# Two-layer gated cross-block kernel (Mamba, experts, Mamba, gated MLP): D * u of layer 1 scaled by ScalarE and transposed by TensorE, and a factor moved into a square root

## What was changed

1. Expert stage: after the GELU and copy of up product 1 of each round, ACT multiplies `u` in place by D (`d_times_u1`), once POOL's `q1` of the unit is done. PE waits for that, and instead of the 4 matmuls against D's diagonal it transposes the scaled `u` with 4 transposes against the identity.
2. The diagonal matrices of layer 1's D are no longer made.
3. Layer 0: `256 / sqrt(v + eps)` is made as `1 / sqrt(v / 256^2 + eps / 256^2)`: scale and bias of the square root change, DVE's multiplication by 256 goes, and a constant is set at the start.
4. Layer 0, batch 0: POOL builds the diagonal matrices of the chunks in `BY_PE` in another order of the program: 2 ahead, then one ahead of `times_c` of each of the steps 0, 1, 2, 3; before, they stood ahead of steps 1, 2, 4, 5.

```diff
@@ sum_chunk (PE)
-                pe.wait_ge(pt_in1[u % 2], 16 * (u // 2) + 16)
-                if u == 0:
-                    pe.wait_ge(diag_ready, 1)
+                pe.wait_ge(du1_done, u + 1)
                 for t in range(TT):
-                    mm(bk[:, t * P:t * P + P], pt[:, u % 2, 0, t * P:t * P + P], diagD[:, u % ET, :],
-                       start=(t == 0), stop=True, skip_group_check=True)
+                    mm(bk[:, t * P:t * P + P], pt[:, u % 2, 0, t * P:t * P + P], ident[:, :],
+                       is_transpose=True, start=(t == 0), stop=True, skip_group_check=True)
@@ scalar
-        def std_of(stats, n, dst, src, done):
+        def std_of(stats, n, dst, src, done, scaled=False):
             act.wait_ge(stats, n)
-            A(dst, src[:, :, 1], ACT.Sqrt, bias=epsc[:, 0:1]).then_inc(done, 1)
+            A(dst, src[:, :, 1], ACT.Sqrt, bias=(epsx if scaled else epsc)[:, 0:1], scale=1 / S_X ** 2 if scaled else 1.0).then_inc(done, 1)
...
+        def d_times_u1(u):
+            act.wait_ge(q1_ready, u + 1)
+            A(pt[:, u % 2, 0, :], pt[:, u % 2, 0, :], ACT.Identity, scale=par[1][:, u % ET, P_D:P_D + 1]).then_inc(du1_done, 1)
...
                         gelu(w, k, g, f)
+                        if g == 0 and f == 1:
+                            d_times_u1(w)
@@ vector
+        V.memset(epsx[:, :], EPS / S_X ** 2)
...
             own.link(V.reciprocal(rstd[:, :], rstd[:, :]))
-            own.link(V.tensor_scalar(rstd[:, :], rstd[:, :], S_X, None, ALU.mult))
...
-        for et in range(ET):
-            ins = V.tensor_scalar(diagD[:, et, :], ident[:, :], par[1][:, et, P_D:P_D + 1], None, ALU.mult)
-        ins.then_inc(diag_ready, 1)
@@ gpsimd
-        diag(0, 0)
-        diag(0, 1)
+        diag(0, BY_PE[0])
+        diag(0, BY_PE[1])
         make_q0(0)
...
-            if b == 0 and s + 2 in BY_PE:
-                diag(0, s + 2)
+            if b == 0 and s + 2 < len(BY_PE):
+                diag(0, BY_PE[s + 2])
             times_c(m)
```

More of the change, by code:

```diff
@@ L117, in build @@
     epsc = sb("epsc", [P, 1])
+    epsx = sb("epsx", [P, 1])
     onec = sb("onec", [P, 1])
@@ L168, in build @@
     y1s = yt[:, 0, :]
-    diagD = yt[:, 1, :].rearrange("p (e m) -> p e m", e=ET)
     half = lambda o, n: pool[:, o:o + n // 2].bitcast(F16)
@@ L232, in build @@
     dA1_zero = sem("dA1_zero")
-    diag_ready = sem("diag_ready")
+    du1_done = sem("du1_done")
     y_out_ready = sem("y_out_ready")
@@ L1251, in beside @@
                 if b:
-                    std_of(stats1, b, rstd[:, :], mv, std1)
+                    std_of(stats1, b, rstd[:, :], mv, std1, True)
                 copy_xd(j1)
@@ L1327, in _ @@
         hadamard_hi(31)
-        std_of(stats1, NB, rstd[:, :], mv, std1)
+        std_of(stats1, NB, rstd[:, :], mv, std1, True)
         act.wait_ge(inv1, NB)
```

## What the kernel has to compute

```python
x = x + tanh(g_xattn[0]) * mamba0(ctx, layernorm(x))   # layer 0
x = x + tanh(g_ffn[0])   * experts(layernorm(x))       # top 2 of 8 experts, chosen over all tokens
x = x + tanh(g_xattn[1]) * mamba1(ctx, layernorm(x))   # layer 1
x = x + tanh(g_ffn[1])   * mlp(layernorm(x))           # silu(x W1) * (x W3), Hadamard, W2
```

```python
state = state * exp(delta * A) + (delta * u) * B
y = sum_over_states(state * C) + D * u     # D: one number per channel
out = y * silu(z)
```

## The kernel as it stood

| | |
|---|---|
| median of 3 runs (lowest to highest) | 1994.09 us (1992.37 to 1994.21) |
| the profiled execution's own time | 1993.08 us |
| its span, first to last instruction | 1991.3 us |
| mean granted clock of PE | 0.956 |

### Profiler output for the unedited kernel

The page is one execution under the profiler, slowest core; times in us unless marked ns, Lnnn a source line. Parts: engine busy times, 40 slices in busy tenths (PEclk is TensorE's granted clock), DMA queues, the critical chain, the costliest instruction groups (busy, mean ns, idle before and its releaser), DMA issues. The chain is left out here.

```text
span 1991.3 us, 25623 instructions
## 1 busy us (share of the span) xinstructions
PE 1828.7 (92%) x9810; PEld 1071.0 (54%) x9810; DVE 1501.6 (75%) x1421; ACT 1074.5 (54%) x1445; POOL 854.8 (43%) x406
## 2 busy tenths in 40 slices
PE   5898898997984899999999999999749999999999
PEld 3676676666674455555555555555434444444444
DVE  5788989989985799999999999999765445432333
ACT  6787787888873555555555555555333322221222
POOL 2688688687692355555445545545300000000000
PEclk8999999999996899999999999999869999999999
DMA  5115216216116511431162115222120121021111
GB/s 196 38 47 189 75 38 224 75 38 230 28 53 236 210 59 59 158 134 59 59 232 102 59 59 213 83 65 74 69 94 12 64 85 63 22 84 64 63 63 42
DMA packets 93789, 189.96 MB, mean 95 GB/s; under 512 B 11122, under 2 KB 27762, under 8 KB 89586
## 3 DMA queue, kind: packets, MB, share of 16 engines
q1 hardware_dynamic: 93682, 188.52, 27.5%
HBM read 156.52 MB, written 31.98 MB: 95 GB/s over the span
## 5 line engine op out<-in xcount | busy, mean ns | idle before, releaser
L909 PE MATMUL ps<-pool 128*128 128x512 f16 x3840 | 854.8, 380 | 23.0 <-DVE pool L1790 19.0
L909 PEld LDWEIGHTS ps<-pool 128*128 128x128 f16 x3840 | 376.5, 98 | 450.1 <-issue 24.4
L2075 POOL TENSOR_TENSOR sc<-sc,bc 128x1024 f32<-128x1024 f32 x128 | 301.9, 2358 | 383.8 <-DVE pool L1803 261.1
L1569 DVE TENSOR_TENSOR_SCAN sc<-sc,ps 128x1024 f32<-128x1024 f32 x128 | 291.6, 2281 | 59.2 <-PE ps L737 42.7
L1961 POOL TENSOR_TENSOR sc<-sc,bc 128x1024 f32<-128x1024 f32 x128 | 306.6, 2408 | 45.2 <-DVE sc L1569 27.9
L1785 DVE TENSOR_TENSOR_SCAN sc<-sc,ps 128x1024 f32<-128x1024 f32 x128 | 292.1, 2282 | 4.3
L1355 ACT ACTIVATE sc<-pt,negA 128x511 f32<-128x511 f32 x256 | 163.8, 710 | 163.5 <-DVE sc L1785 150.6
L711 PEld LDWEIGHTS ps<-bc,x_sb 128*128 128x128 f32 x1536 | 193.8, 204 | 47.9 <-issue 20.1
L711 PE MATMUL ps<-bc,x_sb 128*128 128x128 f32 x1536 | 203.8, 289 | 16.7 <-DVE sc L1569 12.2
L1778 DVE TENSOR_TENSOR ps<-pt,bc 128x1024 f32<-128x1024 f32 x128 | 185.2, 1447 | 5.2 <-DMA x_sb<-z 1.9
L1450 ACT ACTIVATE bc<-ps 128x512 f32<-128x512 f32 x64 | 38.2, 597 | 275.4 <-PE ps L909 275.3
(11 more groups left out here) (160 smaller groups left out, 2088.3 us busy)
## 6 DMA issues: line engine op xcount, KB each, us to landing
pool<-in_w SPq DMA_DIRECT2D x33, 1024.0 KB, 5.5
bc<-bc SPq DMA_DIRECT2D x32, 1024.0 KB, 9.2
bc<-bc SPq DMA_DIRECT2D x40, 512.0 KB, 6.4
pool<-in_W1T SPq DMA_DIRECT2D x9, 1024.0 KB, 7.4
bc<-in_W3T SPq DMA_DIRECT2D x9, 1024.0 KB, 9.6
pt<-prep SPq DMA_DIRECT2D x16, 512.0 KB, 6.2
pool<-w2h SPq DMA_DIRECT2D x16, 512.0 KB, 4.9
pool<-in_inw SPq DMA_DIRECT2D x8, 512.0 KB, 4.6
```

Source lines behind the costliest of these rows:

```text
L909: ins = mm(out, wt[a], tok[b], start=(first and m == 0), stop=(last_k and m == 2))
L1569: V.tensor_tensor_scan(flat(h0[:, m % NH]), flat(dA0[:, m % ND]), ps[:, o:o + 2 * L], 0.0, ALU.mult, ALU.add).then_inc(scan_done, 1)
L2075: ins = G.tensor_tensor(h, h, bc[:, 1, NS * c:NS * c + NS, :], ALU.mult)
```

## On the chip

New time over old: 0.9916, so faster.

The changed kernel takes 1976.79 us (median of 4 runs, 1973.42 to 1979.62), the kernel before 1993.36 beside it (4 runs, 1992.37 to 1994.21): a ratio of 0.9916, 95% interval 0.9898 to 0.9935. That is 16.6 us less, give or take 3.7; the forecast was 13.1 less, and the time lies at the low edge of its range, 1976 to 1988. Measured a second time, the ratio is 0.9909 (0.9888 to 0.9930).

What follows compares the result with a forecast made beforehand. PE bounds the expert stage, a chain through several engines layer 0. The terms 7.4 + 3.0 + 2.8 + 0.2 = 13.4 us take the median from 1994.09 to 1980.7, rounded to 1981 us; range 1976 to 1988.

Steps and rivals of the forecast that it cites:

- D * u by transposes, 16 rounds: Expert stage, PE: 4 transposes replace D's diagonal matmuls, 0.43 for 0.89 us a round; -7.4 us, bounds 0 and -10.7.
- scaling on ACT: Expert stage: 0.80 us of new work fits ACT's idle time ahead of the third GELU, 0.4 us to spare; cost 0.
- diagonals of layer 1's D: Before the barrier: dropping their 0.87 us gains nothing, as SP releases the barrier later; 0.87 if its DMAs were there first.
- POOL's order in batch 0: Layer 0: chunk 3's diagonal built in POOL's idle time, scan of step 3 at 50.8 for 53.78; -3.0 us, bounds 0 and -3.8.
- the multiplication by 256, three places: Layer 0, batches 1 to 3: DVE gains 2.3 us each, PE's idle time limits it; -2.8 us, bounds 0 and -6.9.
- the same in the tail: Tail: the chain is serial, so DVE's dropped multiplication by 256 takes 0.17 us with a gap off the time; -0.2 us.
- the factor of four: Expert stage: transpose mode four times faster for fp32, run 0.89 to 0.22 us, saving 10.7 us; used only as a bound.
- the clock fall: Rival, expert stage: PE's clock falls at the run of 12 transposes behind up product 5; 69 us more, 2050; chance 0.02.
- next on DVE is the softplus chain; its inputs are older: Batch 0, behind scan 3: DVE's chain at 55.99 us has its inputs already, so the 3.0 us gain carries on.
- the side that I had set against itself: Batch 0: chunk 7's diagonal moves from step 5 to step 3, step 3's sum later, step 5's earlier; counted as cancelling.
- PE can move no further than these: Layer 0, batches 1 to 3: PE's waits of 0.57, 0.57 and 1.66 us cap the gain from dropping the multiplication by 256.
- all of DVE's time in layer 0 counts: Rival: 7.4 + 3.8 + 6.9 + 0.2 = 18.3 us less, 1976 us; chance 0.06.

Runs made afterwards that it cites:

- the part alone: Kernel before with only ACT's scaling of u by D and PE's transposes, no diagonals of layer 1's D, layer 0 unchanged: ratio 0.9954, 9.2 us less.
- the extra work on ACT: Changed kernel with 4 or 6 more operations like the scaling on ACT per round, results unread: 0.9931 with 4, 1.0036 with 6, against the kernel before.
- the part left out (PE): Changed kernel without the 4 transposes of the scaled u, so y lacks D * u: ratio 0.9883 to the kernel before; expert stage 6.9 us shorter.
- the kernel in which POOL waits: Kernel before, multiplication by 256 kept; POOL's subtraction at step 16 of each batch also waits for DVE's q * B of step 18: 0.9987, 2.6 us less.
- the one with all but the order: Changed kernel without POOL's new order of diagonals in batch 0: ratio 0.9904 to the kernel before, 19.1 us less, median 1974.76 us.

## Looking back

### Why the forecast held in sign and range, and where a size was off

The terms of the sum against the traces:

| term | forecast | measured |
|---|---|---|
| D * u by transposes, 16 rounds | -7.4 | -7.2 (-6.9 alone) |
| scaling on ACT | 0, covered | 0, with 3.3 us to spare |
| diagonals of layer 1's D | 0 | 0 |
| POOL's order in batch 0 | -3.0 | -2.1 to -2.4 |
| the multiplication by 256, three places | -2.8 | -6.9 to -7.0 |
| the same in the tail | -0.2 | -0.2 |
| lost between scans 52 and 76 | not in the sum | +2.4 |
| sum | -13.4 | -14.0 to -14.4 |

The time itself came out 16.6 to 18.1 us shorter in the two measurements. So the traces' terms come nearer to the forecast's sum than the times do, by luck in part: a term 4.2 too small, one that brought nothing in the end, and a surplus that no run explains.

**Expert stage: right in its mechanism and its size.** Run, round (47.55), scaling (0.71 for 0.80), DVE's wait (0.84 for 0.85) and the barrier came as priced, and the part alone, the extra work on ACT and the part left out (PE) agree. By the factor of four that the Trainium skill gives for the transpose mode ("TensorE: Matmul & The Clock Gate", Terms) the stage would have become shorter by an estimated 10.7 us; the trace has a factor of two, 0.89 to 0.44 us. Neither did the clock fall over the 12 transposes in a row, the granted clock over 640 us being 1.00. The cover for the scaling was reckoned at 0.4 us and is 3.3: the third GELU can come late without lengthening the round, as 4 extra operations left it at 47.53 us.

**POOL's order: right in its place, wrong in what is late next.** The step that failed is "next on DVE is the softplus chain; its inputs are older", costed at the durations of before. Arriving 3 us earlier, the two operations met POOL's diagonals and products and grew from 2.99 to 5.80 us: 2.8 of the 3.0 were given back at once. What came in their place was the side that I had set against itself: chunk 7's diagonal is ready earlier, and PE and DVE no longer wait ahead of scan 7, 2.2 us. That the size came near was luck. And in the whole change the 2.4 us are lost again in batch 1, which no step of the forecast had: it took the order's gain as kept once batch 0 was through.

**The multiplication by 256: mis-sized by 4.2 us.** At the three places the forecast's rule, that the gain is PE's idle time and not DVE's 2.3 us, held: 0.57, 0.57 and 1.66 forecast, 0.6, 0.5 to 0.6 and 1.8 measured. What failed is the step "PE can move no further than these". It stopped the reckoning at the first idle time and took every duration behind it as fixed. A shift of a few tenths of a microsecond there was enough to bring DVE from 0.10 us behind POOL to 0.18 us ahead at step 18, and this turned 3.36 us into 1.21, in batches 1 and 2. POOL pays in DVE's place (3.23 for 2.37) out of idle time. The rival "all of DVE's time in layer 0 counts" had the right size, 6.9, by the wrong way: DVE's 2.3 us at a place were not what came off, and the kernel in which POOL waits shows the 2.1 without them.

### What to carry to other kernels

Where two engines block each other for whole operations, price a pair by who starts first, and look through the trace behind an edit for pairs that start within some tenths of a microsecond of each other: an edit that moves one side flips them, and a wait on the engine that has idle time fixes the order of that pair. Then look at the pairs behind it again: here one gained 2.1 us twice, and in the same trace another lost 4.0. A wait that is removed moves the work behind it next to other work, so the durations of that work are to be priced anew from the rows of its new neighbours. In a stage in which one engine is busy throughout, by contrast, counting its instructions is enough, as long as the engines beside it have time to spare.

### What the runs showed of the hardware

**Small operations of DVE wait out whole operations of POOL.** 128x4 operations took 0.16 us with POOL idle and 1.28 and 2.28 us beside it, and a 128x1024 multiplication 1.21, 3.36 or, behind three rows of POOL, 5.99. Here 0.10 us in the start decided 2.1 us. The Trainium skill ("SBUF — State Buffer", SBUF: two separate sides) has this as an exclusive lock: whichever of a DVE operation with two inputs in SBUF, or in one of its modes that use both pairs of ports, and a GpSimd operation starts first has the pair of ports for the whole instruction, and the other blocks. The rows agree, in both directions: in the changed kernel it is POOL's row that grows, to 3.23 us. In the kernel with POOL's wait, the 5.99 us show that two more operations of POOL went ahead of one of DVE that was already waiting.

**The start, and the way from the last scan to the barrier, each move by some 3 us from trace to trace.** Scan 0 starts between 41.68 and 45.10 us in the fourteen traces, in no relation to the edits. The time from the last scan to the barrier is either 33.2 to 33.9 or 36.2 to 36.5: the kernel before has the longer one in its trace and the changed kernel the shorter (-3.0 in the first table), but the changed kernel's second trace has 36.44. The granted clock falls at the end of layer 0, from 613 us on before and from 616 on after:

```profile
613.00:650.00 37.00, 12.28 (x54) 11.30 (x55) 16.86 (x53) 11.42 (x16) 1.54 (x3) 0.50 0.78 270
```

```profile
616.00:640.00 24.00, 3.96 (x16) 2.13 (x16) 10.46 (x32) 4.58 (x6) 1.27 (x1) 0.51 0.77 255
```

The first is the kernel before, the second the changed one. Before, the fp32 logits of the last tiles run behind the fall, and DVE waits for each of them 1.54 us; after, they run ahead of it:

```profile
624.92 0.17 DVE L1710 TENSOR_SCALAR pool<-ps 128x8 f32<-128x8 f32 x1 [1.54 <-PE ps L899]
```

```profile
615.84 0.17 DVE L1717 TENSOR_SCALAR pool<-ps 128x8 f32<-128x8 f32 x1 [0.73 <-PE ps L899]
```

So of the 17.9 us between the two profiled spans some 3 are owed to where the clock fell and not to the change.

The clock also has a part in what the changed kernel loses in batch 1. Over 300 to 330 us the mean granted clock is 0.89 in it and in the kernel with POOL's wait, where scan 63 is 1.6 and 1.4 us later behind scan 61, and 0.94 in the kernel before and in the one with all but the order, where it is not. That the clock and not something else delays this scan is read from the rows and was not tested.
